# Three value groups moved to one place in the next turn, and the last four heads' transpositions behind its first two projections

## The chip, the core and the metric

One core of a Trainium2 chip runs the whole kernel. The metric is the device time of one execution in microseconds (us); several executions are timed and their median is given. One execution is also recorded by the hardware profiler, and all rows below are of that one.

Engines are named as in the profile: PE is TensorE (matmul), PEld its weight loads, DVE is VectorE, ACT is ScalarE, POOL is GpSimd, SP is SyncE, which issues every DMA of this kernel.

## What is computed

For 32 graphs of 256 nodes with 384 features, two blocks, each with a residual and a layer norm:

```python
# block 1, two layers
u    = triangular mix of (h @ (h Wl^T)^T) and (h @ (h Wr^T)^T), / sqrt(384)
att  = exp(u) * adj / sum
h    = relu(layer_norm(att @ (h Wlin^T + b)))
x1   = layernorm(x + h)
# block 2, 12 heads of 32
s    = q k^T / sqrt(32) + beta * adj, masked where adj is 0
out  = layernorm(x1 + concat(softmax(s) @ v))
```

## The kernel before

The 32 graphs go through in a software pipeline of turns. Turn t works on block 1 of graph n = t + 1 and, interleaved with it, on block 2 (attention) of graph t; some pieces of the attention of graph t - 1 are left over for turn t (`older`). Every engine has its own instruction list, written out by hand, and the engines meet at semaphores: `wait_ge(sig[name], count(name, graph, k))` waits until graph `graph` has done its k-th step of that name. An engine works through its list in order, so an instruction that waits holds back all behind it. The middle turns are one hardware loop; the last turn (no block 1) stands by itself.

fp32 products are made of three fp32r products (a high and a low part of each operand, `split_matmul`, L343 to L345). The order on PE in a turn is: the five projections of layer 0 (`project(0, f)`) with the two products `bilinear(0, j)` among them; six transpositions of x1 (`transpose_x1`, L480); the query/key products `query_key(0)` (18 matmuls); `context(0, .)`; `query_key(1)`, `query_key(2)`; `values(0)`; six transpositions of the hidden state (`transpose_hidden`, L469); `values(1)`; then layer 1, with the 12 heads threaded through it. Of a head h there are: two score matmuls (`head_scores`, L512), the row maximum on DVE (`head_max`, L1026), the exponential on ACT (`heads`, L697), four transpositions of the probabilities on PE (`transpose_head`, L377), and a copy of these to SBUF, mostly on ACT (`copy_transposed`, L618).

Four heads make a group. A group's value product (`head_values`, L393, 16 matmul records) writes the first half of bank 7 of PSUM; ACT copies it out (`copy_values`), PE transposes it back with two transpositions (`transpose_values`, L402) into the second half of that bank, DVE multiplies by the inverse softmax sums (`read_values`, L795 and L802), and POOL adds x1 in place into `o` (`add_x1`, L1203). Groups 0 and 1 have their value product in the graph's own turn, among the heads; group 2, and the transpositions of heads 10 and 11, come in the next turn: the two heads behind `project(0, 0)`, the group behind the x1 transpositions. The copies of the transposed heads have 5 slots (`PT_SLOTS`).

PSUM has 8 banks. Four are shared in turn by all products of the two blocks in a fixed cyclic order (`SHARED`), where each entry names the step that reads its predecessor's bank free. Three are a ring for scores and transposed heads: a transposition of head h goes into the bank that the score of head h + 1 was in, so it waits until DVE has taken the maximum of that one (`wait_ring_free`; for head 7 it is head 8).

POOL works in its own order: the root of the first layer's variance (`roots(0)`, L1226) which DVE's `normalise_hidden` (L913, L915, L922) waits for before PE can transpose the hidden state; the output's normalisation; then `split_x(n + 1)` (L1158 and L1160), which makes the high and the low part of the next graph's transposed x. The next turn's `project(0, 0)` waits for that.

SP issues, per turn: x, then 36 small DMAs that restack the queries and keys of the 12 heads (`stack`, L280, the first 12 after `query_key(0)` has left DVE), then the store of the older graph's output, then the load of the next transposed x (`load_xt`, L265) and of the next adjacency matrices.

Of the kernel before, what the change touches and what calls it, by code (L numbers as in the profile page):

```python
# [26 lines left out]
F32 = mybir.dt.float32  # L27
# [25 lines left out]
    "x1t_filled": DC, "qkv_filled": DC + SC, "qk_filled": HEADS, "pt_filled": HEADS,  # L53
# [3 lines left out]
    "x1t_hi": DC, "qk_hi": 2 * DC, "p_done": HEADS, "pt_act": HEADS - len(PT_ON_VECTOR), "pvt_copied": DC,  # L57
# [4 lines left out]
    "masked_ready": 1, "amask_ready": 1, "x1t_lo": DC, "qk_lo": DC, "v_ready": SC, "max_done": HEADS,  # L62
    "pt_dve": len(PT_ON_VECTOR), "recip_ready": DC, "pv_read": DC, "z_ready": DC, "x1_kept": 1, "stats2_ready": 1, "var2_ready": 1, "out_ready": 1,
# [14 lines left out]
    + [("x1t", k, 1, "x1t_lo", k + 1) for k in range(DC)]  # L78
# [27 lines left out]
PT_SLOTS = 5  # L106
# [18 lines left out]
def two_block_kernel(nc, x, xt, adj, adjt, w_gnn, b_lin, ln_a, ln_b, ln_cols, w_qkv, bqk_cols, bv, beta, out):  # L125
    ctx = ExitStack()
    with ctx:
# [42 lines left out]
        pvt = sb("pvt", [P, S])  # L170
# [3 lines left out]
        last_values = sb("last_values", [P, SC, P])  # L174
# [67 lines left out]
        def ring(what, h):  # L242
            return psum[:, RING_BANK + RING_AT[what, h] % 3, :]

# [95 lines left out]
        def _(pe):  # L340
# [40 lines left out]
            def head_values(chunk, g):  # L381
# [7 lines left out]
                pe.wait_ge(sig["pv_read"], count("pv_read", g, chunk))  # L389
                for k in range(SC):  # L390
                    for quarter in range(HPC):
                        h = chunk * HPC + quarter
                        last = nc.tensor.matmul(psum[quarter * HD:quarter * HD + HD, PV_BANK, 0:S],  # L393
                                                v[:, k, h * HD:h * HD + HD],
                                                probs_t[:, h % PT_SLOTS, k, :], start=k == 0, stop=k == SC - 1)
                last.then_inc(sig["pvt_filled"], 1)

            def transpose_values(chunk, g):

                pe.wait_ge(sig["pvt_copied"], count("pvt_copied", g, chunk + 1))  # L400
                for i in range(SC):
                    last = nc.tensor.transpose(psum[:, PV_BANK, S + i * P:S + (i + 1) * P],  # L402
                                               pvt[:, i * P:(i + 1) * P], ident[:])
                last.then_inc(sig["pv_filled"], 1)

            def body(t, n, gat, gnn, more, older):
# [66 lines left out]
                def transpose_x1(k):  # L473
# [4 lines left out]
                    wait_shared_free(pe, "x1t", k, t, n, gat, gnn)  # L478
                    for s in range(SC):
                        last = nc.tensor.transpose(shared("x1t", k)[:, s * P:(s + 1) * P],  # L480
                                                   x1[:, s, k * P:(k + 1) * P], ident[:])
                    last.then_inc(sig["x1t_filled"], 1)

                def query_key(c):
# [6 lines left out]
                    for i in range(2):  # L491
                        for k in range(DC):
                            pe.wait_ge(sig["x1t_lo"], count("x1t_lo", t, k + 1))
# [76 lines left out]
                if gat:  # L570
# [4 lines left out]
                if gat:  # L575
# [23 lines left out]
            head_transpose(HEADS - 1, B - 1)  # L599
            head_values(2, B - 1)  # L600
# [4 lines left out]
        def _(act):  # L605
# [9 lines left out]
            def copy_transposed(h, g):  # L615
                act.wait_ge(sig["pt_filled"], count("pt_filled", g, h + 1))
                act.wait_ge(sig["pvt_filled"], count("pvt_filled", g, (h - PT_SLOTS) // HPC + 1))
# [3 lines left out]
            def copy_values(chunk, g):  # L621
                act.wait_ge(sig["pvt_filled"], count("pvt_filled", g, chunk + 1))
                act.wait_ge(sig["pv_filled"], count("pv_filled", g, chunk))
                nc.scalar.activation(pvt[:], psum[:, PV_BANK, 0:S], ACT.Copy).then_inc(sig["pvt_copied"], 1)

            def body(t, n, gat, gnn, more, older):
# [46 lines left out]
                def x1_transposed(k):  # L673
                    if not gat:
                        return
                    act.wait_ge(sig["x1t_filled"], count("x1t_filled", t, k + 1))
                    act.wait_ge(sig["qkv_filled"], count("qkv_filled", t, 0))
                    nc.scalar.activation(x1t_hi[:, k, :], shared("x1t", k)[:, 0:S], ACT.Copy).then_inc(sig["x1t_hi"], 1)
# [23 lines left out]
                if older:  # L702
                    copy_transposed(HEADS - 2, t - 1)
                if older:
                    copy_transposed(HEADS - 1, t - 1)
# [14 lines left out]
                x1_transposed(2)  # L720
                exponential(0, 1)
                if older:
                    copy_values(2, t - 1)
# [30 lines left out]
                if gat:  # L754
# [11 lines left out]
                copy_head(8)  # L766
                heads(10)
                heads(11)
                if gat:
                    copy_values(1, t)  # L770
                copy_head(9)
# [10 lines left out]
        def _(dve):  # L782
# [9 lines left out]
            def read_values(chunk, g):  # L792
# [3 lines left out]
                    .then_inc(sig["recip_ready"], 1)  # L796
                dve.wait_ge(sig["recip_ready"], count("recip_ready", g, chunk + 1))
                dve.wait_ge(sig["pv_filled"], count("pv_filled", g, chunk + 1))
                if chunk == 0:
                    dve.wait_ge(sig["out_stored"], count("out_stored", g, 0))  # L800
                dst = last_values[:] if chunk == DC - 1 else o[:, :, chunk * P:(chunk + 1) * P]
                nc.vector.tensor_tensor(dst.rearrange("p i (g d) -> p i g d", d=HD),  # L802
                                        psum[:, PV_BANK, S:2 * S].rearrange("p (i g d) -> p i g d", i=SC, d=HD),
# [503 lines left out]
```

## Time and profile before

| what | us |
|---|---|
| median of 3 executions | 1789.31 |
| lowest and highest of them | 1785.26, 1790.86 |
| the profiled execution: its own time | 1789.24 |
| the profiled execution: from the first to the last instruction (span) | 1787.4 |
| granted TensorE clock, mean over the span | 0.989 |

The median and the profiled execution's own time differ by 0.07 us, so what is worked out on the profiled span carries over; 1.84 us of the time lie outside the span. In a timeline row the columns are the start in us from the span's start, the length, the engine, the line of the kernel, the operation, the tile written and the tiles read, the shapes, and how many instructions the row merges; in brackets the idle time of the engine before it and what ended it. A matmul's recorded length is longer than the distance to the next one, since matmuls overlap in the array: distances between starts are what counts.

### The profile page before, as it was taken

What the parts mean: (1) busy time and instruction counts of PE and PEld (TensorE: products, weight loads), DVE (VectorE), ACT (ScalarE), POOL (GpSimd) and SP (SyncE); (2) the same over time, 40 slices, a digit from 0 to 9 for tenths busy, and PEclk for the clock granted to TensorE, in tenths of its full rate; (3) what the DMA queues carried; (4) which work ended last, traced back from release to release, by engine and by line L of the source; (5) the groups of instructions that cost most, each with busy time, mean ns of one, the idle gap of its engine ahead of it and who ended that gap; (6) DMA issues with size and microseconds to landing.
All of it is one profiled execution on the core that took longest, in us unless ns stands there. A gap on an engine that the chain in (4) does not pass through costs nothing.

```text
span 1787.4 us, 45614 instructions
## 1 busy us (share of the span) xinstructions
PE 1740.3 (97%) x13338; PEld 1637.8 (92%) x13338; DVE 1395.1 (78%) x4365; ACT 1007.2 (56%) x2860; POOL 562.5 (31%) x774
## 2 busy tenths in 40 slices
PE   7999999999999999999999999999999999999975
PEld 7999999999999999999999999999999999999964
DVE  4878778878778878778878778878778878778873
ACT  3356655556655566655566655566655566655554
POOL 2223233233233233223233323233233333233312
PEclk9999999999999999999999999999999999999987
DMA  5123332223332223232223232223232223232212
GB/s 180 42 66 89 78 83 64 71 70 88 79 82 64 70 69 91 76 85 61 70 72 91 76 85 59 71 72 91 76 81 62 71 73 91 76 81 62 71 47 71
DMA packets 132123, 136.74 MB, mean 77 GB/s; under 512 B 21632, under 2 KB 119680, under 8 KB 132096
## 3 DMA queue, kind: packets, MB, share of 16 engines
q1 hardware_dynamic: 132096, 136.41, 28.6%
q8 instruction: 14, 0.23, 0.0%
q14 instruction: 13, 0.11, 0.0%
HBM read 48.24 MB, written 12.58 MB: 34 GB/s over the span
## 4 chain that ended last, share of the span: by engine, by line
PE 92%; DVE 3%; issue 1%; SPq 1%; ACT 1%; DMA 1%; POOL 0%; DVEq 0%; POOLq 0%; ACTq 0%
PE psum L343 23%; PE psum L345 23%; PE psum L344 23%; PE psum L377 10%; PE psum L393 5%; PE psum L512 5%; PE psum L480 1%; PE psum L469 1%; SPq L280 1%; PE psum L402 1%; DVE scores_sb L1026 0%; DMA probs_sb<-w_gnn 0%; DVE e_hi_sb L883 0%; DVE w_lo_sb L823 0%; DVE u_sb L865 0%
## 5 line engine op out<-in xcount | busy, mean ns | idle before, releaser
L697 ACT ACTIVATE probs_sb<-scores_sb,neg_max_sb 128x256 f32<-128x256 f32 x768 | 382.0, 499 | 138.6 <-DVE neg_max_sb L1026 138.6
L1026 DVE CUSTOM_DVE_ANT_0 scores_sb<-psum,amask_sb 128x256 f32<-128x256 f32 x768 | 288.7, 419 | 113.2 <-PE psum L512 81.7
L343 PE MATMUL psum<-act_hi_sb,w_hi_sb 128*128 128x256 f32 x1152 | 337.0, 293 | 6.2 <-DVE w_lo_sb L823 5.6
L345 PE MATMUL psum<-act_hi_sb,w_lo_sb 128*128 128x256 f32 x1152 | 326.6, 284 | 0.0
L344 PE MATMUL psum<-act_lo_sb,w_hi_sb 128*128 128x256 f32 x1152 | 326.4, 283 | 0.0
L377 PE MATMUL psum<-ident_sb,probs_sb 128*128 128x128 f32 x1536 | 234.7, 279 | 6.8 <-DVE neg_max_sb L1026 4.3
L343 PEld LDWEIGHTS psum<-act_hi_sb,w_hi_sb 128*128 128x128 f32 x1152 | 220.4, 191 | 6.5 <-issue 6.5
L344 PEld LDWEIGHTS psum<-act_lo_sb,w_hi_sb 128*128 128x128 f32 x1152 | 220.7, 192 | 0.0
L345 PEld LDWEIGHTS psum<-act_hi_sb,w_lo_sb 128*128 128x128 f32 x1152 | 220.3, 191 | 0.0
L377 PEld LDWEIGHTS psum<-ident_sb,probs_sb 128*128 128x128 f32 x1536 | 175.5, 141 | 43.2 <-issue 15.4
L618 ACT ACTIVATE probs_t_sb<-psum 128x512 f32<-128x512 f32 x320 | 185.2, 589 | 44.5 <-PE psum L377 44.5
L686 ACT ACTIVATE qk_sb<-psum,bqk_col_sb 128x256 fp32r<-128x256 f32 x192 | 80.7, 472 | 196.2 <-PE psum L345 196.2
L1006 DVE SCALAR_TENSOR_TENSOR qk_sb<-psum,bqk_col_sb,qk_sb 128x256 fp32r<-128x256 f32 x192 | 84.1, 479 | 113.6 <-ACT qk_sb L686 106.3
L343 PE MATMUL psum<-x1t_hi_sb,w_hi_sb 128*128 128x256 f32 x576 | 166.6, 289 | 1.3 <-DVE x1t_lo_sb L997 1.3
L637 ACT ACTIVATE n_hi_sb<-psum 128x512 fp32r<-128x512 f32 x192 | 113.6, 592 | 95.9 <-PE psum L345 94.1
L345 PE MATMUL psum<-x1t_hi_sb,w_lo_sb 128*128 128x256 f32 x576 | 163.1, 283 | 0.0
L344 PE MATMUL psum<-x1t_lo_sb,w_hi_sb 128*128 128x256 f32 x576 | 163.1, 283 | 0.0
L512 PE MATMUL psum<-qk_stack_sb 96*128 96x256 f32 x768 | 156.4, 299 | 1.8 <-ACT probs_t_sb L618 1.5
L697 ACT ACTIVATION_READ_ACCUMULATOR probs_sb<-scores_sb,neg_max_sb 128x1 f32 x768 | 144.2, 188 | 0.0
L1158 POOL CAST act_hi_sb<-xt_raw_sb 128x768 fp32r<-128x768 f32 x32 | 29.2, 912 | 361.6 <-DMA xt_raw_sb<-xt 301.7
L853 DVE TENSOR_TENSOR n_lo_sb<-psum,n_hi_sb 128x512 fp32r<-128x512 f32 x192 | 128.6, 683 | 13.0 <-ACT n_hi_sb L637 9.5
L512 PEld LDWEIGHTS psum<-qk_stack_sb 96*128 96x128 f32 x768 | 120.9, 191 | 16.3 <-issue 14.8
(111 smaller groups left out, 4467.3 us busy)
## 6 DMA issues: line engine op xcount, KB each, us to landing
qk_stack_sb<-qk_sb SPq DMA_DIRECT2D x1152, 64.0 KB, 2.0
xt_raw_sb<-xt SPq DMA_DIRECT2D x32, 384.0 KB, 3.5
x_rows_sb<-x SPq DMA_DIRECT2D x32, 384.0 KB, 3.0
out<-o_sb SPq DMA_DIRECT2D x32, 384.0 KB, 2.7
adj_rows_sb<-adj SPq DMA_DIRECT2D x32, 256.0 KB, 2.7
adjt_rows_sb<-adjt SPq DMA_DIRECT2D x32, 256.0 KB, 2.6
scores_sb<-w_gnn SPq DMA_DIRECT2D x2, 576.0 KB, 6.6
probs_sb<-w_gnn SPq DMA_DIRECT2D x2, 576.0 KB, 8.1
```

The lines of the kernel that those rows point to most:

```text
L343: nc.tensor.matmul(dst, a_hi, b_hi, start=first, stop=False)
L344: nc.tensor.matmul(dst, a_hi, b_lo, start=False, stop=False)
L345: return nc.tensor.matmul(dst, a_lo, b_hi, start=False, stop=last)
L377: last = nc.tensor.transpose(ring("pt", h)[:, k * S + i * P:k * S + (i + 1) * P], probs[:, h % 3, i, k * P:(k + 1) * P], ident[:])
L393: last = nc.tensor.matmul(psum[quarter * HD:quarter * HD + HD, PV_BANK, 0:S], v[:, k, h * HD:h * HD + HD], probs_t[:, h % PT_SLOTS, k, :], ...
L512: last = nc.tensor.matmul(ring("qk", h)[:, i * S:(i + 1) * S], qk_stack[0:3 * HD, chunk % 2, slot, 0, i * P:(i + 1) * P], qk_stack[0:3 * H ...
L618: nc.scalar.activation(probs_t[:, h % PT_SLOTS, :, :].rearrange("p k s -> p (k s)"), ring("pt", h), ACT.Copy).then_inc(sig["pt_act"], 1)
L637: nc.scalar.activation(n_hi[:, f, :], bank, ACT.Copy).then_inc(sig["proj_hi"], 1)
L697: last = nc.scalar.activation(probs[:, k % 3, i, :], scores[:, k % 3, i, :], ACT.Exp, bias=neg_max[:, k, i:i + 1], scale=-1.0, accum_out=p ...
L853: nc.vector.tensor_tensor(lo, bank, hi.bitcast(F32), ALU.subtract).then_inc(sig["proj_lo"], 1)
L1006: last = nc.vector.scalar_tensor_tensor(qk[:, c, 3 * i, :], shared("qk", c)[:, i * S:(i + 1) * S], bqk_col[:, i * DC + c:i * DC + c + 1], ...
L1026: last = nc.vector.tensor_tensor_reduce(out=scores[:, h % 3, i, :], in0=ring("qk", h)[:, i * S:(i + 1) * S], in1=amask[:, i, :], scale=-1. ...
```

## The change

The three value groups of graph t - 1 are all worked on at one place of turn t, behind the x1 transpositions: three value products in a row, then `query_key(0)`, then all six back-transpositions. Groups 0 and 1 keep the halves of bank 7 for themselves, and group 2 gets an entry of the shared cycle in place of the third x1 entry; the x1 transpositions now fill two banks (four and two) instead of three. A group is transposed back into the place that it came from; ACT's copies go into parts of `scores`. The transpositions of heads 8 and 9 now come behind the next turn's `project(0, 0)` and those of heads 10 and 11 behind `project(0, 1)`; ACT does the four copies ahead of everything else of the turn. The transposed heads have 12 slots. DVE reads the three groups one after the other ahead of its part of `query_key(0)`, into `new_values`. POOL keeps all of x1 in `o` (`keep_x1`, 768 columns instead of 256) and adds the three groups in one instruction of 768 columns behind `roots(0)`. In the last turn, where nothing follows, the groups keep about their old places. The scratch space kept for descriptors of software DMAs, which this kernel has none of, is made smaller.

```diff
+            return psum[:, PV_BANK, chunk * S:(chunk + 1) * S]      # values_at, chunk < 2
+        return shared("pv", 0)[:, 0:S]                              # chunk 2
...
                 project(0, 0)
                 if older:
-                    transpose_values(1, t - 1)
-                    head_transpose(HEADS - 2, t - 1)
-                if older:
-                    head_transpose(HEADS - 1, t - 1)
-                project(0, 1)
+                    head_transpose(8, t - 1)
+                    head_transpose(9, t - 1)
+                project(0, 1)
+                if older:
+                    head_transpose(10, t - 1)
+                    head_transpose(11, t - 1)
...
                 transpose_x1(1)
-                transpose_x1(2)
                 if older:
+                    head_values(0, t - 1)
+                    head_values(1, t - 1)
+                    wait_shared_free(pe, "pv", 0, t, n, gat, gnn)
                     head_values(2, t - 1)
                 query_key(0)
                 if older:
-                    transpose_values(2, t - 1)
+                    for chunk in range(DC):
+                        transpose_values(chunk, t - 1)
...
                 transpose_head(4)
-                if gat:
+                if not gnn:
                     head_values(0, t)
...
                 transpose_head(5)
-                if gat:
+                if not gnn:
                     transpose_values(0, t)
...
-                transpose_head(8)
+                if not gnn:
+                    transpose_head(8)
                 head_scores(11)
-                if gat:
+                if not gnn:
+                    transpose_head(9)
                     head_values(1, t)
-                transpose_head(9)
...
# ScalarE
+                    for h in range(HEADS - 4, HEADS):
+                        copy_transposed(h, t - 1)
...
# VectorE, rest()
+                    for chunk in range(DC):
+                        sums_inverted(chunk, t - 1)
+                    for chunk in range(DC):
+                        read_values(chunk, t - 1)
                     query_key(0)
-                    read_values(2, t - 1)
...
# GpSimd
-                nc.gpsimd.tensor_tensor(o[:, :, cols], o[:, :, cols], added, ALU.add)
+                nc.gpsimd.tensor_tensor(o[:], o[:], new_values[:], ALU.add)
...
-                nc.gpsimd.tensor_copy(o[:, :, cols], x1[:, :, cols])
+                nc.gpsimd.tensor_copy(o[:], x1[:])
...
                 mask_exponentials()
-                if older:
-                    add_x1(t - 1, 2)
                 roots(0)
                 if older:
+                    add_x1(t - 1)
                     last_root(t - 1)
```

## Rows read from the trace of the kernel before

**Rows 1.** The page: busy time of the engines, and the last chain's shares.
```profile
PE 1740.3 (97%) x13338; PEld 1637.8 (92%) x13338; DVE 1395.1 (78%) x4365; ACT 1007.2 (56%) x2860; POOL 562.5 (31%) x774
...
PE 92%; DVE 3%; issue 1%; SPq 1%; ACT 1%; DMA 1%; POOL 0%; DVEq 0%; POOLq 0%; ACTq 0%
```

**Rows 2.** Timeline of PE: x1 transpositions of turns 1, 30 and 31.
```profile
125.34 0.82 PE L480 MATMUL psum<-ident_sb,x_sb 128*128 128x128 f32 x6
...
1683.08 0.82 PE L480 MATMUL psum<-ident_sb,x_sb 128*128 128x128 f32 x6
...
1734.15 1.12 PE L480 MATMUL psum<-ident_sb,x_sb 128*128 128x128 f32 x4 [8.46 <-DVE x_sb L989]
```

**Rows 3.** Timeline of PE in turn 16, from one first projection to the next.
```profile
917.74 0.37 PE L343 MATMUL psum<-act_hi_sb,w_hi_sb 128*128 128x256 f32 x1
...
935.65 0.38 PE L402 MATMUL psum<-ident_sb,pvt_sb 128*128 128x128 f32 x2
...
943.86 0.82 PE L469 MATMUL psum<-ident_sb,c_sb 128*128 128x128 f32 x6
...
959.45 0.65 PE L377 MATMUL psum<-ident_sb,probs_sb 128*128 128x128 f32 x4
960.03 1.07 PE L393 MATMUL psum<-probs_t_sb,v_sb 128*32 128x256 f32 x16
...
961.37 0.34 PE L343 MATMUL psum<-n_hi_sb,act_hi_sb 128*128 128x384 f32 x1
...
962.93 0.60 PE L377 MATMUL psum<-ident_sb,probs_sb 128*128 128x128 f32 x4
963.37 0.38 PE L402 MATMUL psum<-ident_sb,pvt_sb 128*128 128x128 f32 x2
...
966.10 0.34 PE L343 MATMUL psum<-lin_hi_sb,e_hi_sb 128*128 128x386 f32 x1
...
967.30 0.66 PE L377 MATMUL psum<-ident_sb,probs_sb 128*128 128x128 f32 x4
...
969.45 0.48 PE L512 MATMUL psum<-qk_stack_sb 96*128 96x256 f32 x2
...
971.38 0.36 PE L343 MATMUL psum<-act_hi_sb,w_hi_sb 128*128 128x256 f32 x1
```

**Rows 4.** Timeline of DVE among the heads of turn 16.
```profile
959.68 0.42 DVE L1026 CUSTOM_DVE_ANT_0 scores_sb<-psum,amask_sb 128x256 f32<-128x256 f32 x1 [0.86 <-PE psum L512]
...
961.71 0.42 DVE L1026 CUSTOM_DVE_ANT_0 scores_sb<-psum,amask_sb 128x256 f32<-128x256 f32 x1 [0.45 <-ACT probs_sb L697]
...
964.88 0.42 DVE L879 TENSOR_TENSOR u_sb<-u_sb,adjt_rows_sb 128x256 f32<-128x256 f32 x1 [0.48 <-ACT u_sb L651]
...
966.82 0.42 DVE L1026 CUSTOM_DVE_ANT_0 scores_sb<-psum,amask_sb 128x256 f32<-128x256 f32 x1
```

**Rows 5.** Timeline of SP's DMA issues in turn 16.
```profile
937.81 23.39 SPq L280 DMA_DIRECT2D qk_stack_sb<-qk_sb  x36
...
962.10 0.40 SPq L265 DMA_DIRECT2D xt_raw_sb<-xt  x1
```

**Rows 6.** Timeline of POOL, in turns 14 and 16 and at the end.
```profile
857.73 0.82 POOL L1158 CAST act_hi_sb<-xt_raw_sb 128x768 fp32r<-128x768 f32 x1 [10.68 <-PE psum L345]
...
941.15 0.71 POOL L1226 TENSOR_TENSOR root_sb<-mv_sb,half_sb 128x2 f32<-128x2 f32 x1 [1.97 <-DVE mv_sb L908]
...
966.90 1.83 POOL L1160 TENSOR_TENSOR act_lo_sb<-xt_raw_sb,act_hi_sb 128x768 fp32r<-128x768 f32 x1
...
1777.72 0.72 POOL L1203 TENSOR_TENSOR o_sb<-o_sb,last_values_sb 128x256 f32<-128x256 f32 x1 [2.92 <-DVE last_values_sb L802]
```

**Rows 7.** Timeline of DVE, beside POOL's rows, in turns 14 and 16.
```profile
857.82 1.02 DVE L885 TENSOR_TENSOR e_lo_sb<-u_sb,e_hi_sb 128x256 fp32r<-128x256 f32 x1
...
942.00 0.15 DVE L913 SCALAR_TENSOR_TENSOR scale_sb<-root_sb,eps_sum_sb 128x2 f32<-128x2 f32 x1
...
942.39 0.87 DVE L922 TENSOR_SCALAR c_sb<-c_sb,mv_sb,scale_sb 128x384 f32<-128x384 f32 x2
```

More of the change, by code:

```diff
@@ L77 @@
     + [("u0", 0, 0, "u_product", 1), ("proj0", 4, 0, "proj_lo", 5), ("u0", 1, 0, "u_product", 2)]
-    + [("x1t", k, 1, "x1t_lo", k + 1) for k in range(DC)]
+    + [("x1t", g, 1, "x1t_lo", 1 + g) for g in range(2)]
+    + [("pv", 0, 1, "pv_read", 0)]
     + [("qk", 0, 1, "qk_lo", 1)]
@@ L243, in ring, with values_at, g_is_last, with_bank @@
             return psum[:, RING_BANK + RING_AT[what, h] % 3, :]
+        def values_at(chunk):
+            if chunk < 2:
+                return psum[:, PV_BANK, chunk * S:(chunk + 1) * S]
+            return shared("pv", 0)[:, 0:S]
+        def g_is_last(g):
+            return isinstance(g, int) and g == B - 1
+        def with_bank(chunk, g):
+            return chunk + 1 if g_is_last(g) else max(chunk + 1, 2)
+        def values_copy(chunk, g):
+            if g_is_last(g):
+                return xt_raw[:, chunk, :]
+            return scores[:, chunk, 0, :]
         def transposed(bank, g):
@@ L392, in head_values @@
                         h = chunk * HPC + quarter
-                        last = nc.tensor.matmul(psum[quarter * HD:quarter * HD + HD, PV_BANK, 0:S],
+                        last = nc.tensor.matmul(values_at(chunk)[quarter * HD:quarter * HD + HD, :],
                                                 v[:, k, h * HD:h * HD + HD],
@@ L477, in transpose_x1 @@
                     pe.wait_ge(sig["x1_ready"], count("x1_ready", t, 1))
[L478 to L481, printed above, removed]
+                    wait_shared_free(pe, "x1t", g, t, n, gat, gnn)
+                    bank, chunks = transposed(shared("x1t", g), g)
+                    for i, k in enumerate(range(chunks.start, chunks.stop)):
+                        for s in range(SC):
+                            last = nc.tensor.transpose(bank[:, i, s * P:(s + 1) * P],
+                                                       x1[:, s, k * P:(k + 1) * P], ident[:])
                     last.then_inc(sig["x1t_filled"], 1)
@@ L753, in body @@
                 exponential(1, 0)
-                if gat:
+                if not gnn:
                     copy_values(0, t)
@@ L765, in body @@
                 heads(9)
-                copy_head(8)
+                if not gnn:
+                    copy_head(8)
                 heads(10)
+                if not gnn:
+                    copy_head(9)
                 heads(11)
-                if gat:
+                if not gnn:
                     copy_values(1, t)
-                copy_head(9)
             for m in range(3):
@@ L991, in normalise_x1, with x1_transposed @@
                     last.then_inc(sig["x1_ready"], 1)
[L993 removed]
+                def x1_transposed(g):
                     if not gat:
                         return
[L996 to L997 removed]
+                    dve.wait_ge(sig["x1t_hi"], count("x1t_hi", t, g + 1))
+                    bank, chunks = transposed(shared("x1t", g), g)
+                    nc.vector.tensor_tensor(x1t_lo[:, chunks, :], bank, x1t_hi[:, chunks, :].bitcast(F32),
                                             ALU.subtract).then_inc(sig["x1t_lo"], 1)
@@ L1063, in rest @@
                     first_weight(3)
+                    if older:
+                        for chunk in range(DC):
+                            sums_inverted(chunk, t - 1)
+                        for chunk in range(DC):
+                            read_values(chunk, t - 1)
                     query_key(0)
-                    if older:
-                        read_values(2, t - 1)
                     if not gat:
@@ L1106, in rest @@
                     heads(10)
-                    if gat:
+                    if not gnn:
+                        sums_inverted(0, t)
                         read_values(0, t)
@@ L1139, in _ @@
             rest()
-            read_values(1, B - 1)
-            read_values(2, B - 1)
+            for chunk in (1, 2):
+                sums_inverted(chunk, B - 1)
+                read_values(chunk, B - 1)
             out_stats(B - 1)
```

92 lines of the change are left out of this document (37 added, 55 removed).

## The prediction, made before the changed kernel was run

> **What bounds the kernel now.** I read the page first. PE is busy for 97% of the span, and the chain that ended last lies on PE for 92% [rows 1]: the kernel is worth what PE's list costs, plus PE's waits. The timeline of PE gives the length of a turn: the x1 transpositions of turns 1 and 30 lie 1557.74 apart, 29 turns of 53.72 [rows 2]. Turn 16 takes 971.38 - 917.74 = 53.64 [rows 3]; a few turns are longer, so I work against 53.64. I split a turn at two points: Q, where `query_key(0)` is through (935.65), and P, the next turn's first projection (971.38). Q to P is 35.73, P to Q is 53.64 - 35.73 = 17.91 [rows 3]. The timelines of DVE, SP and POOL then show how late each comes to what PE asks of it [rows 4 to 7].
>
> **PE's list.** Removed between Q and P:
> - Group 0's value product: from 959.45 (four transpositions of head 4) to 961.37 is 1.92 [rows 3]. Four transpositions cost 963.37 - 962.93 = 0.44 [rows 3]; with two score matmuls, taken as 0.24 (half the 0.48 that two overlapped ones show [rows 3]), 1.24 are left. About 0.05 of it is head 4's own wait and stays: 1.20. Its back-transposition: two of the four, 0.22.
> - Head 8's transpositions: 0.44. Group 1 and head 9: from 969.45 to P is 1.93 [rows 3], less 0.24 for head 11's scores: 1.69.
>
> Together 3.55. Added there: the back-transpositions of groups 0 and 1, 0.44. Between P and Q heads 8 and 9 come in, 0.88, group 1's back-transposition goes, 0.22, and two value products come in front of the third. Alone, one takes 1.0 to 1.07 [rows 3]. Its 16 matmuls are four rounds of the group's four heads, which lie side by side in the array; if the last round lasts about 0.4, as one 128x256 matmul does [rows 3], the other three take (1.07 - 0.4) / 3 = 0.22 each. So one behind the other a product costs between 0.9 (no drain between them) and 1.0. I take 0.91, since nothing is waited for between them: 1.82. So Q to P loses 3.11 and P to Q gains 0.88 - 0.22 + 1.82 = 2.48: PE's work falls by 0.63 a turn, 0.45 if the products don't overlap. If nothing else moved, that alone would be 29 x 0.63 = 18 us.
>
> **First wait that grows: head 7.** Head 7's transpositions wait for DVE's maximum of head 8. That runs from 966.82 (its second half) to 967.24, and PE starts at 967.30 [rows 3, 4]. Behind 966.10 there are six matmuls before it; 1.20 for these holds about 0.2 of waiting [rows 3]. Without 1.42 of work ahead of it PE comes at 967.30 - 0.2 - 1.42 = 965.7. Does DVE come earlier too? From head 6 (959.68) on it is all but continuously busy: two waits, 0.45 before head 7 and 0.48 for an exponential [rows 4]. The first falls away, because head 7's scores come earlier; the second stays, and about 0.1 comes in front of it. So DVE gains some 0.4 and PE starts at 966.9. The wait is about 1.2 instead of 0.2: plus 0.98.
>
> **Second: the next x.** P needs POOL's low part of the next transposed x. It is done at 966.90 + 1.83 = 968.73, Q + 33.1 [rows 6], after a chain that starts behind `query_key(0)`: the first stack DMA at 937.81, 36 of them in 23.39, the load at 962.10 [rows 5]. P is at Q + 35.73 today, 2.6 behind it. With 3.11 less work and 0.98 more waiting PE would come at Q + 33.6. And DVE now reads three groups before its part of `query_key(0)`: three PSUM reads of 0.42 each (as the 128x256 reads of [rows 4]), partly under ScalarE's own reading of the same bank, so I put the chain 0.5 later, at Q + 33.6 (bounds 0 and 1.3). Both come at the same time; by itself it costs nothing or 0.1.
>
> **Third: POOL's one large addition.** It replaces additions of 256 columns (0.72) by one of 768, like the 1.83 of `split_x` [rows 6]. It stands behind `roots(0)`, which ends at 941.15 + 0.71 = Q + 6.2 [rows 6], and nothing holds it: POOL runs it from Q + 6.2 to Q + 8.05. In that stretch DVE has the scale of `normalise_hidden` (942.00, Q + 6.35, and 0.44 later in the new order, Q + 6.8) and the normalisation (two, to 943.26) [rows 7], all on SBUF. What happens when DVE's SBUF work meets POOL's is in the trace: at 857.73 POOL starts a cast of 0.82, 0.09 later DVE a 128x256 tensor_tensor, and that takes 1.02, where one of the same shape takes 0.42 [rows 4, 6, 7]. It waited nearly to the cast's end. So I let the scale start at Q + 8.0, and the 1.26 from 942.00 to 943.26 put the normalised rows at Q + 9.3. PE would transpose them at 943.86 + 0.44 = Q + 8.65 [rows 3]: 0.66 of waiting, 0.72 with the restart. Bounds: 0, if DVE isn't held, to 1.25, if the hold passes fully to PE. Everything behind it moves together, DVE too, so this wait does not repay head 7's, and P comes to Q + 34.4, past the chain of the next x.
>
> The row has one instruction of two SBUF inputs that is held; the scale works on two columns. The Trainium skill (SBUF — State Buffer, "Who interferes with whom") states that a Vector instruction with two SBUF inputs, or a tensor_scalar in a two-port mode, and a GpSimd instruction that reads SBUF hold each other off for the whole instruction, by order of issue. By that rule the scale is held whatever its size, and the forecast below stands; if only the normalisation were held, the wait would be about 0.3, the half lock below.
>
> **What is at no cost.** The four copies ahead of ScalarE's turn delay its reading of the first projection to about P + 7; `bilinear(0, 0)` stands behind four projections and eight transpositions, over 9 us. The fuller `keep_x1` runs after the low part of x and ahead of `roots(1)`, which waits for DVE anyway. The two x1 banks carry the same transpositions. Smaller DMA scratch: all DMAs are SP's [rows 5].
>
> **Sum.** A turn: 53.64 - 0.63 + 0.98 + 0.72 = 54.71; 29 of them 1586.6, +28.9 on 1557.7. Ends: turn 0 has no older groups, -1.2. Turn 30 to 31: 1.8 more work ahead of Q, about 0.6 less on DVE ahead of x1: +1.2. Last turn: its `query_key(0)` stands behind two more products (+1.8; the x1 wait of 8.46 [rows 2] comes ahead of them and covers none), the stack starts 0.5 later, and the last addition takes 1.83 instead of 0.72 (+1.1): +3.4. Together +32: span 1819, and with the 1.84 outside it 1821.
>
> **Rivals.**
> - *No hold.* DVE isn't held; then PE's later arrival also removes the 0.2 that it waits at head 0. A turn is the chain Q + 33.65 plus P to Q of 17.91 + 2.48 = 20.39, so 54.04: 29 x 54.04 is +9.5, the ends +2.6: 1801. With the chain not delayed by the reads, 53.54, it is 1787. For it: the scale is tiny. Against: the held row.
> - *Half lock.* 0.4 less a turn: 1809.
> - *More holds.* With DVE about a microsecond later, its second exponential mask (964.88 [rows 4]) falls into the cast that now comes near Q + 30.6. If each turn pays the 0.6 of the held row, 1821 + 17 = 1838.
> - *Work alone, faster.* Head 7's wait doesn't grow, as DVE has its maximum of head 8 at 965.7, from 1.1 earlier than I work out; then a turn is 53.64 - 0.63 and the kernel at 1789 - 18 + 3 = 1774. For it: DVE is idle 22% of the span [rows 1]. Against: in just this stretch it is not, and the next x would have to come sooner as well.
>
> **How the numbers follow.** The forecast has 0.47 (own range 1812 to 1830), no hold 0.19, of which 0.11 within 0.3%, half lock 0.10, more holds 0.10, work alone 0.14. Below 0.3% (5 us) a measurement of this kernel doesn't tell it from no change. So faster 0.14, same 0.11, slower 0.75. The range 1790 to 1832 leaves out work alone and the far end of more holds.
>
> **What would show it.** Right: turns of about 54.7; a transposition of the hidden state that waits for DVE, and a first scale instruction of DVE that takes about 1.3 instead of 0.15; a wait of about 1.2 ahead of head 7; three value products in some 2.8. Wrong: scale instructions of 0.15 (no hold), no wait ahead of head 7 (work alone), or a PE that waits at P for POOL, which would make the next x the bound.

## The result, and the profile after

The changed kernel takes 1830.42 us (median of 4, 1829.07 to 1832.18) where the kernel before, run beside it, takes 1788.75 (1785.26 to 1790.86): 1.0235 times as long, 95% interval 1.0217 to 1.0254. It is slower by 41.7 us; 1821 were forecast, in a range of 1790 to 1832. The profiled span went from 1787.4 to 1828.3, by 40.9.

The page after: busy time, and the last chain's shares, as in [rows 1].

```profile
PE 1735.3 (95%) x13338; PEld 1642.7 (90%) x13338; DVE 1417.5 (78%) x4333; ACT 993.5 (54%) x2828; POOL 553.6 (30%) x710
...
PE 75%; DVE 14%; issue 6%; ACT 3%; DVEq 1%; POOL 0%; DMA 0%; POOLq 0%; SPq 0%; ACTq 0%
```

PE's busy time is 5 us shorter than before while the span is 41 longer, and the chain has moved to DVE for 14% of the span and to "issue" for 6%. So the loss is waits. The timeline of PE says where they lie: the x1 transpositions of turns 1, 30 and 31 (compare [rows 2]), and of turns 16 and 17.

```profile
123.60 0.82 PE L502 MATMUL psum<-ident_sb,x_sb 128*128 128x128 f32 x6
...
947.97 0.82 PE L502 MATMUL psum<-ident_sb,x_sb 128*128 128x128 f32 x6
...
1003.38 0.82 PE L502 MATMUL psum<-ident_sb,x_sb 128*128 128x128 f32 x6
...
1719.36 0.82 PE L502 MATMUL psum<-ident_sb,x_sb 128*128 128x128 f32 x6
...
1770.98 1.54 PE L502 MATMUL psum<-ident_sb,x_sb 128*128 128x128 f32 x6 [6.15 <-DVE x_sb L1020]
```

Up to turn 1: 123.60 against 125.34, 1.7 less. The 29 turns between: 1595.76 against 1557.74, 38.0 more. Turn 30 to 31: 51.62 against 51.07, 0.55 more. The last turn to the end of the span: 57.3 against 53.25, 4.05 more. Together 40.9. The 29 turns are of two lengths: 15 of about 54.73, 14 of about 55.3 (1003.38 - 947.97 = 55.41 is one of these), 55.03 on the mean.

Four things make the turn longer. First the hold. Timeline of POOL and of DVE behind the first product in turn 16, and PE's transposition of the hidden state (before: [rows 6, 7] and the 943.86 of [rows 3]):

```profile
959.04 0.70 POOL L1255 TENSOR_TENSOR root_sb<-mv_sb,half_sb 128x2 f32<-128x2 f32 x1 [5.95 <-DVE mv_sb L940]
959.70 1.85 POOL L1233 TENSOR_TENSOR o_sb<-o_sb,new_values_sb 128x768 f32<-128x768 f32 x1
```

```profile
960.49 1.08 DVE L945 SCALAR_TENSOR_TENSOR scale_sb<-root_sb,eps_sum_sb 128x2 f32<-128x2 f32 x1
961.60 0.17 DVE L947 RECIPROCAL scale_sb<-scale_sb 128x2 f32<-128x2 f32 x1
961.80 0.87 DVE L954 TENSOR_SCALAR c_sb<-c_sb,mv_sb,scale_sb 128x384 f32<-128x384 f32 x2
```

```profile
962.73 0.87 PE L489 MATMUL psum<-ident_sb,c_sb 128*128 128x128 f32 x6 [0.22 <-DVE c_sb L954]
```

The scale of two columns starts 0.79 into POOL's addition and takes 1.08, where the same instruction took 0.15 [rows 7]; it ends, at 961.57, when the addition does, at 961.55. PE's transposition comes 0.56 after the matmul of 962.17 ahead of it, where that distance is 0.17 without a wait: 0.38 lost on the mean, and 0.21 more as the transpositions restart slowly, 0.59 in all. The scale is held in 30 of the 32 graphs.

Second head 7. The waits view of PE, its two longest sums (columns: what waited, for what; us in total, times, longest), and the two forms the wait takes in turns 15 and 16:

```profile
PE psum L397 <- DVE neg_max_sb L1058: 42.9, 34, 1.7
PE psum L489 <- DVE c_sb L954: 6.8, 31, 0.3
```

```profile
931.15 0.66 PE L397 MATMUL psum<-ident_sb,probs_sb 128*128 128x128 f32 x4 [1.04 <-DVE neg_max_sb L1058]
...
986.51 0.66 PE L397 MATMUL psum<-ident_sb,probs_sb 128*128 128x128 f32 x4 [1.68 <-DVE neg_max_sb L1058]
```

Before, that wait summed to 4.3 over the whole span. The difference between the two is the third, POOL's cast of the next x meeting DVE's second exponential; first POOL, then DVE, in turns 15 and 16:

```profile
929.66 0.96 POOL L1192 CAST act_hi_sb<-xt_raw_sb 128x768 fp32r<-128x768 f32 x1 [10.55 <-DMA xt_raw_sb<-xt]
...
984.20 0.83 POOL L1192 CAST act_hi_sb<-xt_raw_sb 128x768 fp32r<-128x768 f32 x1 [10.38 <-DMA xt_raw_sb<-xt]
```

```profile
929.52 0.42 DVE L917 TENSOR_TENSOR e_lo_sb<-u_sb,e_hi_sb 128x256 fp32r<-128x256 f32 x1
...
984.24 1.06 DVE L917 TENSOR_TENSOR e_lo_sb<-u_sb,e_hi_sb 128x256 fp32r<-128x256 f32 x1
```

In turn 15 DVE is 0.14 ahead: it takes its 0.42, and it is POOL's cast that lasts longer, 0.96. In turn 16 POOL is 0.04 ahead, and DVE takes 1.06. That happens in 14 turns, and those are the 14 long ones; in the kernel before it happens in 4.

The fourth was not foreseen. At the next first projection PE loses about 0.24, for no engine's sake: head 11's two score matmuls start at 932.94 and the projection at 933.41, 0.47 later where two such matmuls take 0.24.

```profile
932.94 0.40 PE L534 MATMUL psum<-qk_stack_sb 96*128 96x256 f32 x2
933.41 0.38 PE L363 MATMUL psum<-act_hi_sb,w_hi_sb 128*128 128x256 f32 x1
```

There the hardware loop closes. Before, a value product and head 9's transpositions stood in front of it, and the projection followed without a gap.

### The profile page after: what moved, and what is told of

Its sections match the earlier page's. It is cut to its first block, busy times and chain, and to the rows that moved or that the text cites. A ratio compares the mean times of both kernels' runs of the same rounds, so it can differ in the third digit from the quotient of the medians.

```text
span 1828.3 us, 45449 instructions
## 1 busy us (share of the span) xinstructions
PE 1735.3 (95%) x13338; PEld 1642.7 (90%) x13338; DVE 1417.5 (78%) x4333; ACT 993.5 (54%) x2828; POOL 553.6 (30%) x710
## 3 DMA queue, kind: packets, MB, share of 16 engines
q1 hardware_dynamic: 132096, 136.41, 27.9%
## 4 chain that ended last, share of the span: by engine, by line
PE 75%; DVE 14%; issue 6%; ACT 3%; DVEq 1%; POOL 0%; DMA 0%; POOLq 0%; SPq 0%; ACTq 0%
PE psum L363 19%; PE psum L365 18%; PE psum L364 18%; PE psum L397 7%; PE psum L413 5%; PE psum L534 4%; DVE scores_sb L1058 3%; DVE u_sb L897 2%; DVE scale_sb L945 2%; DVE u_sb L911 2%; PE psum L489 2%; PE psum L502 1%; DVE e_hi_sb L915 1%; PE psum L422 1%; DVE c_sb L954 1%
## 5 line engine op out<-in xcount | busy, mean ns | idle before, releaser
L397 PE MATMUL psum<-ident_sb,probs_sb 128*128 128x128 f32 x1536 | 228.2, 278 | 48.5 <-DVE neg_max_sb L1058 42.9
L646 ACT ACTIVATE probs_t_sb<-psum 128x512 f32<-128x512 f32 x320 | 180.9, 585 | 37.0 <-PE psum L397 37.0
L1255 POOL TENSOR_TENSOR root_sb<-mv_sb,half_sb 128x2 f32<-128x2 f32 x64 | 49.6, 775 | 309.0 <-DVE mv_sb L940 309.0
L363 PE MATMUL psum<-w_hi_sb,act_hi_sb 128*128 128x384 f32 x384 | 134.1, 349 | 0.0
L834 DVE TENSOR_TENSOR new_values_sb<-psum,recip_sb 128x256 f32<-128x256 f32 x96 | 34.9, 418 | 125.0 <-PE psum L422 108.8
```

The lines of the kernel that those rows point to most:

```text
L363: nc.tensor.matmul(dst, a_hi, b_hi, start=first, stop=False)
L397: last = nc.tensor.transpose(ring("pt", h)[:, k * S + i * P:k * S + (i + 1) * P], probs[:, h % 3, i, k * P:(k + 1) * P], ident[:])
L646: nc.scalar.activation(probs_t[:, h % PT_SLOTS, :, :].rearrange("p k s -> p (k s)"), ring("pt", h), ACT.Copy).then_inc(sig["pt_act"], 1)
L1255: nc.gpsimd.tensor_tensor(root[:], mv[:, :, 1], half[:, 0, :], ALU.pow)\
```

## The experiments

Each is a median of 4 executions; the ratio is to the kernel before, run on the same chip (1787.2 to 1787.3 in every group; for the changed kernel, the comparison above). A turn is the mean over the 29 turns from 1 to 30. "Held" is worked out from the trace: DVE's time over the shortest instruction of the same kind, summed over the execution, for the scale, and for the three instructions of the layer 1 exponentials (mask, cast, low part).

(The numbers are those of the kernels; there is no 6.)

| kernel | us | ratio, 95% | turn | held: scale | held: exponentials | clock |
|---|---|---|---|---|---|---|
| before | 1787.3 | 1 | 53.72 | 0.2 | 4.3 | 0.989 |
| after | 1830.4 | 1.0217 to 1.0254 | 55.03 | 27.9 | 10.1 | 0.988 |
| 1 addition ahead of the root | 1808.9 | 1.0105 to 1.0139 | 54.30 | 0.2 | 1.9 | 0.988 |
| 2 before, with the large addition | 1821.8 | 1.0177 to 1.0211 | 54.87 | 34.7 | 18.1 | 0.990 |
| 3 heads 8, 9 at home | 1833.1 | 1.0245 to 1.0279 | 55.03 | 27.9 | 4.6 | 0.989 |
| 4 as 1, head 8 first | 1801.3 | 1.0062 to 1.0095 | 54.14 | 0.2 | 10.1 | 0.987 |
| 5 as 4, x early | 1845.8 | 1.0315 to 1.0349 | 55.58 | 0.2 | 62.2 | 0.981 |
| 7 as 1, group 0 at home | 1797.7 | 1.0041 to 1.0075 | 53.98 | 0.2 | 6.1 | 0.988 |
| 8 as 7, group 1 too | 1805.9 | 1.0088 to 1.0122 | 54.24 | 0.2 | 5.0 | 0.990 |
| 9 as 8, head 8 first, x early | 1901.1 | 1.0619 to 1.0654 | 57.43 | 0.2 | 62.7 | 0.967 |
| 10 as 7, head 8 first | 1877.1 | 1.0488 to 1.0523 | 56.62 | 0.2 | 67.1 | 0.972 |
| 11 as 10, queries first | 1913.1 | 1.0684 to 1.0726 | 57.80 | 0.1 | 60.1 | 0.965 |
| 12 as 7, queries first | 1916.0 | 1.0695 to 1.0731 | 57.99 | 0.2 | 66.9 | 0.963 |
| 13 as 10, low part waits | 1804.2 | 1.0076 to 1.0109 | 54.18 | 0.2 | 9.5 | 0.990 |

**1. The addition ahead of the root.** The same instruction, in another place of POOL's list.

```diff
-                roots(0)
                 if older:
                     add_x1(t - 1)
+                roots(0)
+                if older:
                     last_root(t - 1)
```

> The large addition of POOL stands ahead of the first root instead of behind it, where POOL idles. Theory (POOL's addition holds VectorE's scale and normalisation off, and the later VectorE runs its second exponential mask into POOL's cast): the scale takes 0.15 again instead of 1.08, the transpositions of the hidden state wait for nothing, the second mask is no longer held (14 of 29 turns now), turns fall from 55.03 to about 54.0 and the time from 1830 to about 1800, still 0.5% over the kernel before, since head 7's wait of 1.2 stays. Rival (the moved work alone makes the turn long, the hold is hidden): the time stays within 4 us of 1830.

1808.9: half of the loss is gone, somewhat less than expected. POOL's and DVE's timeline behind the first product:

```profile
947.83 1.85 POOL L1233 TENSOR_TENSOR o_sb<-o_sb,new_values_sb 128x768 f32<-128x768 f32 x1 [2.41 <-DVE new_values_sb L834]
951.39 0.71 POOL L1255 TENSOR_TENSOR root_sb<-mv_sb,half_sb 128x2 f32<-128x2 f32 x1 [1.71 <-DVE mv_sb L940]
```

```profile
952.84 0.15 DVE L945 SCALAR_TENSOR_TENSOR scale_sb<-root_sb,eps_sum_sb 128x2 f32<-128x2 f32 x1
```

The addition is over 3.2 before the scale, which takes its 0.15 again, and PE doesn't wait for the hidden state. No second exponential is held either, and 28 of the 29 turns are 54.3 (the last is 54.0). The hold was the place of the addition, not its size. A turn is 0.73 shorter: about 0.6 of the hold and 0.3 of the long turns go, and 0.2 come back, the wait at head 0, which the hold had covered. Head 7's wait is as long as in the short turns after (1.04 of idle time), and PE waits 0.24 at head 0, as it had before.

**2. The addition without the change.** The kernel before, with an addition of 768 columns behind `roots(0)` whose result nobody reads (the scratch space for descriptors made smaller, as in the change).

```diff
                 roots(0)
                 if older:
+                    pool.wait_ge(sig["x1_ready"], count("x1_ready", t, 1))
+                    nc.gpsimd.tensor_tensor(spare[:], x1[:], x1[:], ALU.add)
                     last_root(t - 1)
```

> The kernel before, with one useless POOL addition of 768 columns of x1 to itself behind the first root, nothing else moved (and the smaller DMA scratch, to have room for its result). Theory (the hold by itself is the price): the scale starts 0.15 after the addition and takes about 1.7, the transpositions of the hidden state, which have 0.6 to spare, wait about 1.1, in 31 turns: 1789 + 34 = 1823, a few us more where the cast holds VectorE as well. Rival (0.6 of cover is enough, or a two-column instruction isn't held): 1789, within 3.

1821.8. One instruction of POOL, on which nothing depends, costs the kernel before 34.5 us. POOL's addition and DVE's scale in one turn:

```profile
958.11 1.47 POOL L1253 TENSOR_TENSOR spare_sb<-x_sb 128x768 f32<-128x768 f32 x1
```

```profile
958.28 1.31 DVE L914 SCALAR_TENSOR_TENSOR scale_sb<-root_sb,eps_sum_sb 128x2 f32<-128x2 f32 x1
```

The scale takes 1.31, to the end of the addition, PE waits for the hidden state (15.1 in 31 times), and the second exponential, pushed into the cast, is held in all 29 turns, so that head 7 waits too (17.2, against 4.3). With the restarts, the first costs a turn 0.85 and the second 0.48, and the wait at head 0 falls by 0.18: the 1.15 that a turn is longer. More is held here than the theory counted, while its time fits.

**3. Heads 8 and 9 at home.** The change, with the transpositions of heads 8 and 9 and their copies back in the graph's own turn.

```diff
...
                 context(1, 1)
-                if not gnn:
-                    transpose_head(8)
+                transpose_head(8)
                 head_scores(11)
-                if not gnn:
-                    transpose_head(9)
+                transpose_head(9)
...
```

> The changed kernel with the transpositions of heads 8 and 9 and their copies back in their own turn; the three value groups stay together. Theory (the loss is POOL's hold and head 7's wait, and PE's list is what counts): moving four-instruction groups along PE's list changes nothing, 1830 within 5. Rival (the four copies ahead of ScalarE's turn hold back its reading of the first projections, and that is the loss): 1815 or less.

1833.1, and a turn as long as after. Where these transpositions stand has next to no part in the loss on balance, though two things cancel in it: the second exponential is held in 4 turns instead of 14, and a short turn takes 54.96 instead of 54.73, as head 9's transpositions now start 0.32 behind head 11's scores, where 0.12 is the distance without a wait. They don't cover the 0.24 at the loop's end either: the projection comes 0.67 after the start of head 9's four transpositions, which take 0.4.

**4. Head 8's maximum ahead of the second exponential**, on 1.

```diff
                     mask_scores(1, 1)
+                    heads(8)
                     mask_exponentials(1)
                     project(1, 4)
-                    heads(8)
```

> As the first of these, and VectorE takes the maximum of head 8 ahead of its second exponential mask instead of behind it. Theory (head 7's transpositions wait 1.2 for VectorE's maximum of head 8, which stands behind the mask): that wait falls to about 0.3; then the next turn's first projection comes up against POOL's low part of the next x, at Q + 33.2, and the turn is about 53.6, the time about 1789, 11 less than the first of these; up to 0.6 a turn more if the later mask meets POOL's cast. Rival (VectorE is the bound there whatever the order): no better than the first of these, 1800.

1801.3, 7.6 better than 1 and not the 20 that the theory gave. Head 7's wait is gone (34.2 to 1.9), and two others have come, each about half a microsecond a turn, where PE stands now for the second context product and for the next x:

```profile
PE psum L363 <- DVE lin_lo_sb L885: 15.3, 31, 2.4
PE psum L363 <- POOL act_lo_sb L1194: 14.9, 19, 1.0
```

One of the 29 turns takes 56.9: there DVE's cast is held to 0.95 and its low part to 1.99, and PE waits 2.4 for them. In experiment 5 these two are held in every turn.

**5. The next x early**, on 4. SP issues its load ahead of the last 12 stack DMAs (the expectation says 24; 12 is what was run).

```diff
                     stack(1, t)
+                if gnn and more:
+                    load_xt(n + 1)
                 if gat:
                     stack(2, t)
...
                 if gnn and more:
-                    load_xt(n + 1)
```

> Addition ahead of the root, head 8's maximum first, and the load of the next x issued before the last 24 stack DMAs. In the kernel with head 8 first the wait ahead of head 7 was gone, but PE waited 14.9 us in 19 turns at the next first projection for the low part of the next x. Theory (the next x had become the bound there): that wait goes, 1787 to 1790. Rival (PE then waits as long for DVE at the second context product, whose exponentials head 8 has pushed back, or POOL's earlier cast holds DVE): about 1801.

1845.8: neither. The wait for x is gone, and the kernel is 44 us slower. POOL, then DVE, in one turn:

```profile
937.90 0.82 POOL L1193 CAST act_hi_sb<-xt_raw_sb 128x768 fp32r<-128x768 f32 x1 [9.26 <-PE psum L366]
938.81 2.09 POOL L1195 TENSOR_TENSOR act_lo_sb<-xt_raw_sb,act_hi_sb 128x768 fp32r<-128x768 f32 x1
```

```profile
938.79 0.42 DVE L912 TENSOR_TENSOR u_sb<-u_sb,adjt_rows_sb 128x256 f32<-128x256 f32 x1
939.25 1.80 DVE L916 CAST e_hi_sb<-u_sb 128x256 fp32r<-128x256 f32 x1
941.09 0.92 DVE L918 TENSOR_TENSOR e_lo_sb<-u_sb,e_hi_sb 128x256 fp32r<-128x256 f32 x1
```

The whole preparation of x now lies on the exponential: DVE's cast takes 1.80 instead of 0.29, its low part 0.92 instead of 0.42, and PE waits 2.2 at the second context product, in every turn. The cast no longer waits for its load but for PE's last matmul that reads what its tile held before (the bracket; so in 31 of 32 graphs), so it meets the exponential in the same way each time. The rival named the place; the price was far above the one it gave.

**7. Group 0's product at home**, on 1: PE alone does it in its own turn; copy, back-transposition and read stay in the next.

```diff
                 if older:
-                    head_values(0, t - 1)
                     head_values(1, t - 1)
...
                 transpose_head(4)
-                if not gnn:
+                if gat:
                     head_values(0, t)
```

> Addition ahead of the root, and only PE's product of group 0 moved back to its own turn, behind head 4's transpositions; its copy, its back-transposition and its read stay in the next turn. Theory (the product was the cover of head 7's wait): the wait falls from 1.26 to about 0.2, the row of three products loses about 0.9, the product standing alone costs about 1.2, so a turn falls from 54.30 to about 53.55 and the time from 1809 to about 1787. Rival (DVE is late by a chain of its own and goes back with PE): the wait stays over 0.8, no less than 1805.

1797.7. In the short turns the distance from the last matmul to head 7 falls from 1.39 to 0.54, 0.42 of it, with the restart, a wait; the product costs 0.33 more than in the row of three, and a short turn goes from 54.30 to 53.84. The cover was PE's work, as the theory has it, though not for all of it; six turns meet the cast and are 0.6 longer. It is the fastest variant run, and slower than the kernel before.

**8. Group 1's product at home as well**, behind head 11's scores.

```diff
-                    head_values(1, t - 1)
                     wait_shared_free(pe, "pv", 0, t, n, gat, gnn)
...
                 if not gnn:
                     transpose_head(9)
+                if gat:
                     head_values(1, t)
```

> As the kernel with group 0's product at home, and group 1's product too in its own turn, at the end behind head 11's scores. Theory (a value product ahead of the loop's jump hides the 0.24 that PE's sequencer shows there): 0.24 less at the first projection, some 0.2 more for two products that stand alone: 1787 or a little less, 1783 to 1789, and the first projection without idle time ahead of it. Rival (the 0.24 is not hidden by queued work): 1792 or more.

The gap at the loop's end is closed. The product starts at 922.67 and the projection exactly 1.00 later, a product's length, as if no loop lay between:

```profile
922.67 1.07 PE L413 MATMUL psum<-probs_t_sb,v_sb 128*32 128x256 f32 x16
923.67 0.39 PE L363 MATMUL psum<-act_hi_sb,w_hi_sb 128*128 128x256 f32 x1
```

But 1805.9, 8 slower than 7: with a single product left between the x1 transpositions and `query_key(0)`, PE waits 0.27 there for DVE's low part of x1 (9.8 in 31 times). The row of products had covered that too.

**9. Both at home, head 8 first, x early**: the edits of 8, 4 and 5 together.

> Both products at home, head 8's maximum first and the early load of x. Theory (PE's list is the bound again once the waits at head 7, at the second context product and at the next x are covered): a turn of about 53.2, 1776 to 1784, faster than the kernel before. Rival (the second context product waits for DVE's exponentials as it did with head 8 first): 1787 or more.

1901.1, the theory fell as in 5, and by more.

**10. Group 0 at home and head 8 first**: the edits of 7 and 4, without 5's.

> Addition ahead of the root, group 0's product at home, and DVE's maximum of head 8 ahead of its second exponential. Theory (head 7's remaining 0.37 goes, and the next x, which bounded the kernel with head 8 first at Q + 33.9, has room, since P to Q lost 0.9): a turn of 53.3 to 53.5 after 53.98, so 1778 to 1784, faster than the kernel before. Rival (the pushed-back exponentials meet POOL's cast and are held by it, as with the early load): 1797 or more.

1877.1. The rival, and more than it: without any change to a load, the cast and the low part of x now fall on the exponential (60 us for its cast and low part, 6.9 for the mask). Each of the two edits by itself had gained. POOL's low part and DVE's cast of the exponential in one turn:

```profile
954.23 1.87 POOL L1193 TENSOR_TENSOR act_lo_sb<-xt_raw_sb,act_hi_sb 128x768 fp32r<-128x768 f32 x1
```

```profile
954.45 1.80 DVE L914 CAST e_hi_sb<-u_sb 128x256 fp32r<-128x256 f32 x1
```

What follows PE's wait for DVE is in the windows of one turn (columns: stretch, length, busy time and instructions of each engine, granted clock, DMA share, GB/s):

```profile
950.00:955.00 5.00, 5.00 (x37) 4.93 (x35) 3.73 (x13) 4.12 (x13) 1.60 (x2) 1.00 0.49 149
955.00:957.70 2.70, 0.41 (x4) 0.20 (x2) 2.67 (x4) 0.67 (x2) 1.93 (x2) 1.00 0.00 0
957.70:958.90 1.20, 1.17 (x7) 1.17 (x8) 1.20 (x7) 0.50 (x2) 0.00 (x0) 1.00 0.42 37
958.90:962.40 3.50, 3.50 (x18) 3.50 (x18) 3.33 (x15) 1.57 (x8) 0.00 (x0) 0.51 0.18 62
962.40:968.00 5.60, 5.60 (x51) 5.60 (x50) 4.64 (x10) 3.62 (x10) 2.43 (x5) 1.00 0.16 47
```

PE, idle for 2.33 in the second stretch, goes on at full clock and then works 3.5 us at a granted clock of 0.51, the lower of its two levels (1.2 GHz). There one 128x256 matmul follows the other by 0.21 instead of 0.12, some 1.5 us more in this turn. So the wait of 2.3 costs nearly 4 here. It doesn't in every turn: 17 of the 29 have the lower clock and take 57.27 on the mean, and the other 12, with waits as long (2.2 to 2.6), take 55.68.

**11 and 12. The queries ahead of the reads.** DVE does its part of `query_key(0)` before it reads the three groups; 11 on 10, 12 on 7.

```diff
+                    query_key(0)
                     if older:
                         for chunk in range(DC):
                             sums_inverted(chunk, t - 1)
                         for chunk in range(DC):
                             read_values(chunk, t - 1)
-                    query_key(0)
```

> As the one with group 0 at home and head 8 first, and DVE's part of the first query product ahead of the three reads, which brings SP's stack, the load of x and POOL's cast some 0.4 earlier. Theory (the next x bounds those turns): up to 0.4 a turn less, 1770 to 1782. Rival (POOL's cast and subtraction then meet DVE's exponentials, and the hold costs more than the chain gains): slower than its neighbour, by up to the 2 a turn of the early load.

> As the kernel with group 0's product at home (head 8 in its old place), and DVE's part of the first query product ahead of the three reads. There the next x doesn't bound, so an earlier chain gives nothing: 1797 if the cast still misses DVE's exponentials, up to 1814 (0.6 in every turn) if it now meets the second of them each time.

1913.1 and 1916.0: 36 us more than 10, 118 more than 7. Behind the query product the first stack comes 0.36 earlier and the load of x 0.27, but POOL's cast comes 0.4 later than in 7 and 10. PE now waits about 0.7 a turn for the reads, which free their banks later (21.4 and 21.5 in all), and the cast, which in 7 and 10 waited for its load, waits in 30 of 32 graphs for PE's last matmul that reads what its tile held before. So the cast and DVE's exponentials both follow PE and meet in every turn. In 12 the cast starts 0.03 ahead of DVE's, and PE waits 2.46 at head 7:

```profile
914.38 0.82 POOL L1191 CAST act_hi_sb<-xt_raw_sb 128x768 fp32r<-128x768 f32 x1 [10.44 <-PE psum L365]
915.29 1.83 POOL L1193 TENSOR_TENSOR act_lo_sb<-xt_raw_sb,act_hi_sb 128x768 fp32r<-128x768 f32 x1
```

```profile
914.41 0.94 DVE L914 CAST e_hi_sb<-u_sb 128x256 fp32r<-128x256 f32 x1
915.38 2.02 DVE L916 TENSOR_TENSOR e_lo_sb<-u_sb,e_hi_sb 128x256 fp32r<-128x256 f32 x1
```

The rival of 11 was right in kind; the expectation of 12 counted only the 0.6 of a held low part, and both instructions are held, 2.25 together, with the lower clock on top, in 27 turns of 29 in 11 and in 28 in 12.

**13. The low part of x waits for the exponential**, on 10. The work is the same; POOL waits between its cast and the subtraction.

```diff
                 pool.wait_ge(sig["xt_hi"], count("xt_hi", g, 1))
+                if masked is not None:
+                    pool.wait_ge(sig["e_lo1"], count("e_lo1", masked, SC))
                 nc.gpsimd.tensor_tensor(act_lo[:], xt_raw[:], act_hi[:].bitcast(F32), ALU.subtract)\
...
-                    split_x(n + 1)
+                    split_x(n + 1, n)
```

> The kernel with group 0 at home and head 8 first, which took 1877.1, with one wait more: POOL starts the low part of the next x only when DVE is through with its second exponential. Theory (the 1877 came from POOL's low part holding DVE's cast of the exponential for up to 1.8, PE's wait behind it, and the clock that then fell): the wait costs POOL some 1.1 a turn, but PE's 2.3 a turn go, a turn of 53.4 to 53.9, so 1780 to 1795. Rival (the late exponential, or head 8's place, is by itself what PE waits for): not under 1860.

```profile
918.66 0.82 POOL L1191 CAST act_hi_sb<-xt_raw_sb 128x768 fp32r<-128x768 f32 x1 [11.05 <-DMA xt_raw_sb<-xt]
920.71 1.84 POOL L1195 TENSOR_TENSOR act_lo_sb<-xt_raw_sb,act_hi_sb 128x768 fp32r<-128x768 f32 x1 [1.22 <-DVE e_lo_sb L916]
```

```profile
919.80 0.29 DVE L914 CAST e_hi_sb<-u_sb 128x256 fp32r<-128x256 f32 x1
```

A wait of 1.22 put into POOL's list takes 73 us off: 1877.1 to 1804.2. DVE's cast takes 0.29 again, and the clock is back at 0.990. The time ends above the 1780 to 1795 expected: POOL's cast alone still holds DVE's mask (8.8 in 29 instances), and PE still waits about 0.5 a turn for the second context product (14.9 in 31 times). That settles the cause in 10: it was the hold, not the late exponential. 5, 9, 11 and 12 were not run with such a wait; that the hold is their cause too is read from the same held instructions in the table.

## Why the prediction was right, and where it was off

- *What bounds.* Right: PE's list and its waits decide. The next x did not bind (its low part is done 33.15 to 33.6 after Q, P comes at 34.45), as worked out; it does once head 7's wait is gone (experiment 4).
- *PE's work.* The forecast had Q to P lose 3.11 and P to Q gain 2.48. P to Q is 20.28 where 17.91 + 2.48 = 20.39 was said, and the three products in a row take 2.73 (said: 2.8). Q to P is 34.45 in a short turn; with the waits taken off (1.05 more at head 7, 0.59, 0.24, and 0.16 less at head 0) that is a loss of 35.73 + 1.72 - 34.45 = 3.00. Right to about a tenth.
- *Head 7.* Said: from 0.2 to 1.2. Measured: 1.04 of idle time, 1.26 with the restart, in the short turns. Experiment 7 puts part of the covered work back and 0.85 of it goes.
- *The hold.* Said 0.72, measured 0.59; the scale, said to take 1.3, takes 1.08. Experiments 1 and 2, the addition moved and the addition alone, show it to be the cause. By the rule cited from the Trainium skill (SBUF — State Buffer, "Who interferes with whom"), two SBUF inputs are enough, whatever the size: the trace agrees, with 128x2 held to the end of a 128x768 addition.
- *A turn.* 54.71 was said; the 15 short turns are 54.73. That agreement rests in part on two errors that cancel: the 0.24 at the loop's end was not foreseen, and the 0.2 at head 0, which was left in the sum, is gone after (0.05). The second has its reason: head 0 hangs on the hidden state, whose transposition was late itself. In the rival without a hold that wait was said to fall away; experiment 1 shows it still there, 0.24, since the chain from the hidden state to head 0 moves with PE.
- *The step that failed: more holds.* It was a rival with every turn paying 0.6, at 1 in 10, and the sum had none of it. The trace has it in 14 of 29 turns at 0.57: 55.03 - 54.73 = 0.30 a turn, 8.6 us. That is the difference between 1821 and 1830, which is just past the forecast's own range of 1812 to 1830. The rival named the mask; what is held is the subtraction two instructions behind it. In 28 of 30 turns POOL's cast starts between 0.29 ahead of that subtraction and 0.19 behind it, and which of the two is first changes from turn to turn; the right sum had half the price in it.
- *The ends.* Ahead of turn 1 -1.7 (said: -1.2), turn 30 to 31 +0.55 (said: +1.2), the last +4.05 (said: +3.4): together +2.9, said +3.4.

What stays open is which part of the sequencer's work the 0.24 at the loop's end is; only that a value product in front hides it (8) and head 9's transpositions don't (3) is shown.

## What to carry to other kernels

Ahead of moving an instruction on POOL, lay its stretch over DVE's: here an addition of 1.85 held a DVE instruction of two columns to its end, and the price was paid by whoever waited for the held one. When work is taken from the bounding engine, ask which waits that work had covered: here one value product covered head 7, another the gap at the loop's end, the row of three the low part of x1. And an earlier transfer isn't safe by being earlier, since it moves the work that it starts (experiment 5); if two engines meet within some tenths of a microsecond, put the order there by a wait (experiment 13) or count on both outcomes.

## What the hardware showed that was not expected

- DVE's cast with one SBUF input (128x256 to fp32r, 0.29) is held as well: 1.80 to 1.81 in experiments 5, 10 and 11. The prediction had reckoned with instructions of two inputs, though the trace of the kernel before has such a cast once, for graph 0: 1.82, from 54.65, behind POOL's low part of x from 54.42. The Trainium skill (SBUF — State Buffer, "Who interferes with whom") names casts among the instructions that can take both ports; the trace agrees. DVE's instructions that read PSUM and one SBUF operand kept their times beside POOL: after, the maxima of 0.41 behind the held row at 984.24 run under POOL's low part of x (985.11 to 986.98).
- The loser is not always DVE: the low part of x takes 2.09 instead of 1.83 on POOL in experiment 5, and its cast 0.96 instead of 0.82 in turn 15 of the changed kernel, where DVE came first.
- A wait of PE of 2.3 us was followed by 3.5 us at the lower clock (experiment 10), with about 1.2 us at full clock between, in some turns and not in others: in experiment 5 PE waits 2.19 in each turn, and 8 of the 29 have the lower clock and are 1.5 longer. After waits of 1.0 to 1.7 in the changed kernel the mean granted clock stayed at 0.988.
